# Graph attention and a routed feed-forward on one core: how many residual rows ScalarE makes before it copies the first logits

### What does this kernel compute?

```python
# x: 6250 x 256; src, dst: 106250 edges (both directions and self loops), sorted by dst
h = layernorm(x)
xh = (h @ W).reshape(N, 8, 32)
e = leaky_relu((xh * att_src).sum(-1)[src] + (xh * att_dst).sum(-1)[dst], 0.2)
alpha = segment_softmax(e, dst)
out = segment_sum(xh[src] * alpha[:, :, None], dst).reshape(N, 256) + bias
out = (out - mean(out, 0)) * rsqrt(var(out, 0) + 1e-5) * gamma + beta    # batch norm
x1 = x + (out + h)
t = layernorm(x1)
logits = t @ Wr + br                      # 8 experts, the best 2 of each node
y = sum over the best 2 of weight * expert_e(layernorm(t))   # W1: 256x1024, gelu, W2: 1024x256
result = x1 + y
```

### What does the change do?

Two constants change. `RESID_AHEAD` is the number of residual rows that ScalarE makes ahead of the first copy of logits. `LATE_AT` is the tile whose copy is followed by residual row 35, the first of the rows that are loaded late. Which row follows which copy changes with them; the work of every engine stays the same.

```diff
         TURN_RING, X1_RING, SPREAD = len(TURNS), 6, 6
-        RESID_AHEAD, LATE_AT = 24, 16
+        RESID_AHEAD, LATE_AT = 12, 24
         KEPT_DOWN = 16.0
```

### What did one profiled run look like?

The page is one execution under the profiler, slowest core; times in us unless marked ns, Lnnn a source line. Parts: engine busy times, 40 slices in busy tenths (PEclk is TensorE's granted clock), DMA queues, the critical chain, the costliest instruction groups (busy, mean ns, idle before and its releaser), DMA issues.

```text
span 1912.1 us, 37628 instructions
## 1 busy us (share of the span) xinstructions
PE 1678.6 (88%) x10798; PEld 1169.3 (61%) x10798; DVE 1393.0 (73%) x3802; ACT 1106.8 (58%) x2386; POOL 1213.9 (63%) x1157
## 2 busy tenths in 40 slices
PE   7678898998988989888899888846999999999997
PEld 5445554554544545445454444634999899998996
DVE  6686877877778777787778879897666666666664
ACT  3555676766667766676667765773443434434443
POOL 1377777777777777777777777202566566665553
PEclk9889999999999999999999999976999999999999
DMA  8655446455554555645555444592323333333232
GB/s 280 214 147 145 123 142 166 119 156 158 141 166 120 155 157 143 166 121 152 159 144 157 131 127 119 193 345 103 49 47 54 49 49 52 49 52 52 47 45 33
DMA packets 124147, 240.41 MB, mean 126 GB/s; under 512 B 25065, under 2 KB 82997, under 8 KB 122773
## 3 DMA queue, kind: packets, MB, share of 16 engines
q0 software_dynamic: 62800, 147.76, 32.8%
q1 hardware_dynamic: 51816, 80.51, 12.8%
q10 hardware_dynamic: 9340, 9.73, 1.5%
HBM read 195.47 MB, written 43.30 MB: 125 GB/s over the span
## 4 chain that ended last, share of the span: by engine, by line
PE 42%; POOL 26%; DVE 12%; issue 11%; DMA 7%; ACT 1%; DVEq 1%; POOLq 0%; ACTq 0%; SPq 0%
POOL gather_ring L1136 26%; PE bank L2068 14%; PE bank L2085 14%; PE bank L1263 6%; DMA gather_ring<-node_table,src_slot 4%; PE bank L1229 4%; DVE acc L1160 1%; PE bank L720 1%; PE bank L2049 1%; PE bank L976 1%; ACT r_ring L1395 1%; DMA out_rows<-y,token_idx 1%; DVE gather_ring L1188 1%; DVE feat L1411 1%; DMA raw_idx<-src_pad,edge_tile_i 1%
## 5 line engine op out<-in xcount | busy, mean ns | idle before, releaser
L1136 POOL DMA_INDIRECT gather_ring<-node_table,src_slot x879 | 837.6, 953 | 268.2 <-issue 253.5
L1229 PE MATMUL bank<-ones 128*128 128x512 bf16 x1787 | 557.5, 391 | 72.8 <-ACT gather_ring L1304 61.1
L1263 PE MATMUL bank<-gather_ring,onehot 128*128 128x264 f32 x1758 | 564.2, 403 | 53.7 <-DVE gather_ring L1188 53.0
L1263 PEld LDWEIGHTS bank<-gather_ring,onehot 128*128 128x128 f32 x1758 | 290.7, 194 | 266.1 <-DVE gather_ring L1188 228.8
L1160 DVE TENSOR_TENSOR acc<-acc,bank 128x264 f32 x879 | 368.7, 419 | 17.6 <-PE bank L1263 15.1
L1188 DVE TENSOR_TENSOR gather_ring<-gather_ring,bank 128x256 f32<-128x256 f32 x879 | 360.2, 410 | 0.3 <-ACT bank L1303 0.3
L2158 POOL DMA_INDIRECT out_rows<-y,token_idx x105 | 200.6, 1911 | 220.9 <-DMA out_rows<-y,token_idx 159.7
L1229 PEld LDWEIGHTS bank<-ones 128*128 128x128 bf16 x1787 | 170.7, 100 | 219.2 <-issue 98.0
L2127 ACT ACTIVATE hid<-bank,cols 128x256 f32<-128x256 f32 (+1 forms) x448 | 210.4, 551 | 148.1 <-PE bank L2068 145.1
L2068 PE MATMUL bank<-xe,w_hi 128*128 128x256 f16 (+1 forms) x1792 | 285.3, 267 | 1.7 <-DVE xe L1990 1.5
L2085 PE MATMUL bank<-w,hid_hi 128*128 x1680 | 278.2, 273 | 0.0
(11 more groups left out here) (316 smaller groups left out, 1965.9 us busy)
## 6 DMA issues: line engine op xcount, KB each, us to landing
w_stage<-in_L_ffn_W SPq DMA_DIRECT2D x16, 1024.0 KB, 7.5
dst_row<-dst_rows SPq DMA_DIRECT2D x110, 128.0 KB
gather_ring<-node_table,src_slot POOLq DMA_INDIRECT x879
w_split<-w_out SPq DMA_DIRECT2D x32, 256.0 KB
w<-w_split SPq DMA_DIRECT2D x8, 1024.0 KB, 9.2
node_table<-acc ACTq DMA_DIRECT2D x24, 264.0 KB
r_ring<-in_x_lanes SPq DMA_DIRECT2D x7, 896.0 KB, 6.6
xt<-in_x_lanes SPq DMA_DIRECT2D x24, 256.0 KB, 5.0
```

What stands on the lines that cost most here:

```text
L1136: e.indirect_dma_start(out=gather_ring[:, b % GB, j, :], out_offset=None, in_=node_table, in_offset=bass.IndirectOffsetOnAxis(ap=src_slot[ ...
L1229: e.matmul(to[:, :].rearrange("p (k n) -> p k n", k=2), halves[:, 0:P], halves.rearrange("p (a n) -> p a n", a=1).broadcast_to([P, 2, 2 * ...
L1263: e.matmul(bank[AGG[s % len(AGG)]][:, 0:ROW], onehot[:, b % OHB, j, :], gather_ring[:, b % GB, j, :], start=True, stop=True).then_inc(summ ...
```

### What were the times without the change?

| what | value |
|---|---|
| time, median of 3 runs | 1914.09 us (1912.76 to 1914.47) |
| the profiled execution | 1913.94 us, its span 1912.1 us |
| PE busy in the span | 1678.6 us (88%) |
| DVE busy | 1393.0 us (73%) |
| POOL busy | 1213.9 us (63%) |
| ACT busy | 1106.8 us (58%) |
| first and last residual row of ScalarE (L1395), start | 1221.6 and 1252.5 us |
| POOL's gathers of the expert stage (L2137): idle before them | 125.8 us, of which 94.1 us until VectorE wrote the token list |

### What happened to the run time?

The kernel needs nearly the same time, 0.24% less.

The kernel after takes 1911.12 us, the kernel before 1915.78 us (medians of 17 runs each): a ratio of 0.9976 with an interval of 0.9969 to 0.9982, so 4.6 us or 0.24% faster. The median of the kernel before lies 1.7 us above that of its three runs that were known at first (1914.09 us). The profiled execution of after has a span of 1908.2 us, against 1912.1 us. Busy times hardly moved (ScalarE 1106.8 to 1107.5 us, VectorE 1393.0 to 1393.3 us): the work is the same, only its order is another.

The account below looks back on a forecast made before the run. ScalarE's 24 rows ahead of the first copy were taken to hold up the other engines until tile 10, VectorE being the limit after it. 1914.09 - 4.5 (loop) + 0.1 (square roots) = 1909.7 us, range 1908.3 to 1911.6.

Parts of the forecast that it names:

- ScalarE's 24 residual rows ahead of the first copy of logits: Start of the tile loop: rows end at 1233.46, TensorE's six banks stay full, VectorE idles 3.01 us before tile 6.
- one sum of 4.5 us to tile 10: Tile loop: after the change VectorE reaches tile 10 at 1233.95 instead of 1238.46, 4.5 us sooner.
- tiles 7 to 9 slowed by TensorE's lower clock: Tile loop: after its idle time TensorE runs at its lower clock, the four matmuls of tile 8 taking 1.11 us.
- the twelve rows to end just before x1 of tile 0 was done: Loop start: twelve rows of 0.495 us end at 1227.5, x1 of tile 0 at 1227.87; copy 0 waits for nothing else.
- a copy with a row behind it to fit into VectorE's 0.657 us per tile: Tile loop: a copy and a row take ScalarE less than 0.657 us, so it keeps up, twelve rows ahead.
- TensorE was to run out of banks no more: Tile loop: TensorE never runs out of banks and VectorE keeps 0.657 us a tile from tile 5 on.
- no gain and 0.1 us of cost: Late rows: 0.1 us is taken off the gain for ScalarE's square roots, which stand behind one more residual row.
- the forecast was 1236.8: Late loads: those for rows 42 to 48 are issued about 1236.8 and land about 6.6 us later, at 1243.4.
- near 1248: Late in the loop: rows 42 to 48, landed at 1243.4, are first used near 1248.
- the loop's gain through VectorE's routing chain to the end: Behind tile 10: VectorE's chain through the routing lists sets the expert stage's start, so nearly all 4.5 us reach the end.
- The way to a slower kernel that the prediction priced: Loop: TensorE at its lower clock for twenty tiles, 0.46 us more each, +4.7 net, 1918.8 us; chance of slower 0.03.

### Why was the prediction right, and where its numbers were off?

**What bounded the loop.** The prediction said that ScalarE's 24 residual rows ahead of the first copy of logits kept TensorE's six banks full, so that VectorE stood still before tile 6. That is the main cause, and it is shown: with 24, 35 and 18 rows ahead VectorE idled 3.01, 8.97 and under 0.1 us before tile 6, and from its first x1 to the sum of the router's scores it took 40.31, 45.73 and 36.03 us; with the twelve rows of the change it took 35.85 us. With the late rows in their new place in both, 24 and 18 rows ahead gave 40.40 and 36.03 us. The changed kernel took 1911.12 us against 1915.78 us, a ratio of 0.9976 (0.9969 to 0.9982), and the loop alone became 4.46 us shorter.

**The two parts of the gain.** The prediction counted one sum of 4.5 us to tile 10: the idle time, and then tiles 7 to 9 slowed by TensorE's lower clock. Both parts are there. Without the wait for a bank tile 6 starts 3.87 us after tile 0 instead of 6.98, 3.1 us sooner. The time from tile 6 to tile 10 went from 4.03 to 2.63 us, 1.4 us less; with thirteen filler products in TensorE's waiting time, and nothing else changed, it fell to 2.65 us while the 3.01 us of idleness stayed. In the kernel before TensorE was idle for 3.35 us ahead of tile 6, as its row there shows:

```profile
1233.57 0.29 PE L1793 MATMUL bank<-shift_parts,part_rows 128*128 128x264 bf16 x1 [3.35 <-ACT logits L1831]
```

The four matmuls of tile 6 still took 0.63 us; over tiles 7 to 9 the granted clock was 0.52, and with the filler it was 1.00. The prediction took the row of tile 9 for that of tile 8; all three slow tiles took the same 1.11 us, so the sum stood. By the Trainium skill ("TensorE: Matmul & The Clock Gate", section "What's actually happening") the throttled clock is the default and activity releases it; the trace agrees, with 0.52 behind the idle time and 1.00 where there was none.

**Twelve rows are few enough, and ScalarE keeps up.** The prediction expected the twelve rows to end just before x1 of tile 0 was done, and a copy with a row behind it to fit into VectorE's 0.657 us per tile. In the changed kernel ScalarE waited 0.35 us for x1 of tile 0 before its first copy, and tiles 0 to 10 came as expected, tile 10 at 6.50 us after tile 0. One detail missed: TensorE was to run out of banks no more, but late in the loop it waited twice for a copy, 0.93 and 1.16 us, behind VectorE's work on the variances; the kernel before has such waits there too (0.53 and 1.11 us), and VectorE, which is the limit there, lost nothing by them. Eighteen rows would have done nearly as well: the first copy has only to be done when TensorE wants a bank for tile 6, 2.6 us after x1 of tile 0 in the changed kernel; with eighteen rows it came 2.96 us after it, at a cost to VectorE of 0.16 us.

**The late rows and their loads.** The prediction gave them no gain and 0.1 us of cost. With only the late rows moved, and 24 rows still ahead, the ratio was 1.0004 (0.9994 to 1.0014), though the chain of waits of the kernel before had led through their load for 6.58 us. From tile 10 to the sum of the scores VectorE takes 29.30 us with the late rows in their old place (before, and with the filler products) and 29.35 or 29.36 us in the new one (after, with 18 rows ahead, and with the late rows alone): the cost is 0.05 us. Whether that is ScalarE's square roots, for which the prediction added 0.1 us to the time, isn't shown. The load of rows 42 to 48 was issued at 1237.45 us, the forecast was 1236.8, and the stage began 0.66 us later in this execution, so it came on time. The first use of these rows was forecast near 1248 and came near 1250: 0.66 us of that is the later start, and the rest VectorE's work on the variances, which the forecast left out. Nothing waited for the load.

**Whether it reaches the end.** The prediction carried the loop's gain through VectorE's routing chain to the end, one for one. From the sum of the scores to the token list it is 42.8 us before (1267.76 to 1310.6) and 42.4 us after (1263.96 to 1306.4), and the first matmul of the experts moved from 1318.6 to 1314.2 us, as the two rows of that line show, first before, then after:

```profile
L2068 PE MATMUL bank<-xe,w_hi x1792: 219/273/421, 1318.6 to 1894.6; 128*128 128x256 f16 x175, 128*128 128x128 f16 x25
```

```profile
L2068 PE MATMUL bank<-xe,w_hi x1792: 219/273/421, 1314.2 to 1890.2; 128*128 128x256 f16 x175, 128*128 128x128 f16 x25
```

So the 4.46 us of the loop, less the 0.66 us by which the stage began later in this execution, are 3.8 us at the sum of the scores and grow to 4.2 us at the token list and 4.4 us at the experts' first matmul; the 0.4 us up to the token list belong to the clock of the list matmuls and not to the change (last part). At the end of the span 3.9 us are left (1912.1 to 1908.2), 0.5 us of the last 594 having gone the other way. Over single executions that can't be told from chance, and the ratio over all runs agrees with the loop's gain. **The total** was forecast as 1909.7 us, 4.4 us under the 1914.09 us known then; measured were 1911.12 us and 4.6 us by the ratio. The difference of 1.4 us lies in the time of the kernel before, whose median over 17 runs is 1.7 us higher than over the first three (less the 0.3 us by which the medians gained more than 4.4), not in a term of the sum. The way to a slower kernel that the prediction priced, TensorE at its lower clock for twenty tiles in spite of the change, didn't come: from 1231 to 1256 us, to near the end of the loop, the granted clock was 1.00.

**What stays open.** With 35 rows ahead the times say 1.0040 where the stretch says 5.42 us, which is 1.0028; the interval holds both. The trace with 35 rows ahead shows no loss beyond the loop: the experts' first matmul comes 4.7 us later than before (1323.3 against 1318.6 us), and the span is 3.9 us longer. But that execution is the fastest of the five (1917.80 us, median 1920.34), so a further loss in the others stays open. That the thirteen filler products shorten the whole kernel by the 1.4 us of the loop isn't shown by its times, 0.9993 (0.9984 to 1.0003), only by the trace.

### What carries over to other kernels?

Work that an engine does ahead of the copy that frees a ring costs nothing until the ring is full, and its full length from then on: count how long the others take to fill the ring (here TensorE wanted a freed bank 2.6 us after VectorE's first sum began) and put no more in front than fits, the rest behind the copies. A load or a wait on the chain of waits isn't a cost until its removal moves the next engine; here 6.58 us on the chain were worth nothing. Where TensorE is made to wait, add what the tiles behind the wait take at the lower clock, here 1.4 us on top of 3.1.

### What did the runs show of the hardware?

The clock reaches further than the loop. The last list matmuls of the routing (L1823) are the same in both kernels and stand on VectorE's path. In the profiled execution of before they took 1.44 us, in that of after 0.98 us:

```profile
1306.70 1.44 PE L1823 MATMUL bank<-segment_tile,segment_rows 128*128 128x105 f16 x13
```

```profile
1302.90 0.98 PE L1823 MATMUL bank<-segment_tile,segment_rows 128*128 128x105 f16 x13
```

The windows over them, before and then after:

```profile
1306.70:1308.20 1.50, 1.44 (x16) 1.11 (x13) 0.02 (x1) 0.58 (x3) 0.00 (x0) 0.50 0.00 0
```

```profile
1302.90:1303.90 1.00, 0.98 (x16) 0.74 (x13) 0.00 (x0) 0.58 (x3) 0.00 (x0) 1.00 0.00 0
```

The granted clock was 0.50 before and 1.00 after, with the same work ahead of them. From the sum of the scores to the token list the six profiled kernels take 42.4 to 42.9 us in no order that follows their rows: 42.9 with 18 rows ahead, which is among the fastest, and 42.4 with 35, the slowest. The order is that of these matmuls: they took 0.98 to 0.99 us where the way was 42.4 or 42.5 us long, 1.24 us where it was 42.7, and 1.44 us where it was 42.8 or 42.9. So the 0.4 us by which this part was shorter in the changed kernel are not put down to the change: why the clock was up in one execution and not in the other wasn't tried, and a difference of this size from a single trace is no gain.
